# A differential-attention layer on one core: first stacks copied within SBUF, a third result buffer, one value projection moved, weight copies and sums respaced

## The chip, the cores and the metric

The kernel runs on one core of a Trainium2 chip. Five engines work beside each other: TensorE (PE, with its weight loads as PEld), VectorE (DVE), ScalarE (ACT), GpSimd (POOL) and SyncE (SP), which here issues all DMAs and does nothing else. The metric is the device time of one execution in microseconds (us). The kernel before takes 1255.41 us, the median of 3 runs (1253.77 to 1257.96).

## What the reference computes

For two sequences of 1024 tokens with 512 features:

```
q1, k1, q2, k2, v = x @ w.T for five weights, cut into 16 heads of 32 features
attn = softmax(q1 k1^T / sqrt(32)) - lam * softmax(q2 k2^T / sqrt(32))
x = layernorm(x + (attn @ v) @ o_w.T)
w1, w3, w2 -> ternary: s = mean|w|; w = clip(round(w / s), -1, 1) * s
x = layernorm(x + (silu(x @ w1.T) * (x @ w3.T)) @ w2.T)        (hidden size 1365)
```

## The kernel before

**Units.** The attention is cut into 256 units of 128 queries and one head (`UNITS`). Sixteen units make a step (`STEP`): four query tiles of one group of four heads. There are 16 steps; step i takes sequence i // 8, half of its tokens as queries and head group i % 4. In most steps the head is the outer loop, in every fourth step the query tile is.

A unit n works on two score maps (a = 0, 1), one for each softmax. TensorE multiplies the stacks (`scores`, L451: two matmuls of 512 columns for each map, L460), VectorE takes the negative row maximum (L849), ScalarE the exponential with its sum (L675), VectorE the two reciprocals and the factor (L856, L860), GpSimd blends the two maps (L1122, L1125). Three units later TensorE transposes the blend (`flip`, L473) and ScalarE copies it out (L683). Per four units `values` (L497, L505) multiplies with the values in `v_st`.

**Stacks.** Scores need float32 precision from a faster format, so q and k are split into a high and a low part and stacked on 96 partitions: `q_st` holds (high, high, low), `k_st` (high, low, high), for each of four heads of the group. `load_stack` (L1237) fetches one head in six DMAs from a DRAM scratch `qk`.

**Side jobs.** Between its score matmuls TensorE does one side job per unit, half of it in the second half of unit s and half in the first half of unit s + 1; s is the slot. `SLOT` (L136 on) says which: slots 7, 11, 15, ... are value products, others projections (80 jobs `JOBS`, of 512 tokens by 128 features each), and from slot 98 on the output projection and the feed-forward network of one token tile after another. Ahead of unit 0 stand the first `HEAD_JOBS` = 8 projections; job 8 has slot 0, 9 has 1, and so on. The first sequence's 40 jobs end in slot 40. Slots 41 and 42 are empty. The second sequence's jobs begin at slot 44 (`FIRST_X1_SLOT` = 43 and skipping 43), after x of the second sequence was loaded (`load_x`, at unit `X1_LOAD_AT` = 39) and split by ScalarE in units 42 and 43 and by VectorE in 44 to 47.

**From a job's result to a stack.** ScalarE takes the high part from PSUM (`take_hi`, L705), VectorE the low part (`take_lo`, L885), into one of two buffers (p % 2), and SyncE stores both to DRAM (`store_job`, L1210). `take_hi` of job p waits until the stores of job p - 2 have landed. Value jobs have a buffer of their own, `out_v`, with two places as well. Weights come in tiles (`load_w`, L1185), three in a ring, and are split by ScalarE at the end of the units of `W_HI_AT` (tiles 6 and 7 at unit 2) and by GpSimd a unit later.

**The order on SyncE.** SyncE works off one list written out by `sync_program` (L1329). First the weights and x of the head; then for each of the six q and k jobs its store and, one job behind, the first head's part of the stack (`load_first_stack`, L1227), three DMAs of 64 KB that wait for the store to land and read DRAM. Then weight tile 5, the stacks of heads 1, 2, 3 with the stores of the jobs 6 and 7 (values) between them, tile 6. Then unit by unit: the store of the job two slots back, attention results, values of the step (unit 16 i + 5), stacks of the next step (`stack_at`), weights, ternary chunks, and so on. A DMA whose wait is not met holds up all behind it.

**Ternary weights.** The three feed-forward weights are read in 24 chunks of 352 KB to sum them (`sum_chunk`, VectorE, unit 5 + k), the totals are taken at slot `TOTAL_SLOT` = 31, and in 24 more chunks they are compared and rounded (`compare`, `make_ternary`, VectorE, at `tern_at(k)` = 36 + 9 k // 4 and one unit later), and stored to DRAM (`store_ternary`, another unit later; two buffers). The chunk loads go three units ahead. When all projections are done, `load_ffn_weights` (L1300) loads the result at unit `FFN_AT` = 99: three DMAs of 1.4 MB, one behind the other. At unit 101 the values of step 6 are loaded, which the product at slot 103 needs; the first tile's hidden layer is at slot 108, the down projection at 116.

## Time and profile before

| what | value |
|---|---|
| median of the timed runs | 1255.41 us |
| profiled execution, its own time | 1260.25 us |
| its span | 1258.5 us |
| TensorE busy | 1190.6 us, 95% |
| ScalarE busy | 1026.1 us, 82% |
| VectorE busy | 998.3 us, 79% |
| GpSimd busy | 974.9 us, 77% |
| granted TensorE clock, mean | 0.983 |
| DMA: moved, mean rate | 189.97 MB, 151 GB/s |

The page has the busy time of each engine first, then the span in 40 slices (a busy share in tenths per slice, TensorE's clock and the DMA engines' share below), the DMA queues, the chain of waits that ended last, and the costliest groups of instructions. A busy share is a mean over stages. The start, the first sequence, the stretch around unit 100 and the tail have different limits, so the trace was also read by windows and in order of time.

### The profile page before, as it was taken

The page shows a single profiled execution, that of the slowest core. Times are in us where ns is not written, and L with a number is a line of the kernel's source. Part 1 is how long each engine was busy: PE and PEld are TensorE (multiplying, and loading weights), DVE is VectorE, ACT ScalarE, POOL GpSimd, SP SyncE. Part 2 cuts the span into 40 slices and gives each one's busy share as a digit, 9 for nine tenths or more (in the row PEclk, how much of TensorE's full clock was granted, in tenths as well). Part 3 has the DMA queues.
Part 4 walks back from the last instruction along what each step waited for, and adds up shares of the span by engine and source line. Part 5 has one row for each costly group of instructions (what it writes and reads, how often), then busy time and mean ns, then how long its engine had stood idle before and what let it go on. Part 6 is the DMA issues. An engine that isn't in the chain of part 4 may idle for free.

```text
span 1258.5 us, 30570 instructions
## 1 busy us (share of the span) xinstructions
PE 1190.6 (95%) x11482; PEld 952.6 (76%) x11482; DVE 998.3 (79%) x1857; ACT 1026.1 (82%) x2009; POOL 974.9 (77%) x650
## 2 busy tenths in 40 slices
PE   9798999899999999969999999999999999999898
PEld 8586887788777778758788787787787887877653
DVE  3487887797988997758888898898898888888643
ACT  3587888877878888869899899898998998999530
POOL 2577888667887889868889888898888888989332
PEclk9898999999999999979999999999999999999999
DMA  7969896865598686854174453432473534420300
GB/s 242 261 182 256 245 234 205 248 166 162 183 276 262 203 250 184 264 125 107 35 172 122 107 135 86 121 105 62 112 171 94 127 89 116 104 66 17 105 1 34
DMA packets 129810, 189.97 MB, mean 151 GB/s; under 512 B 13120, under 2 KB 70720, under 8 KB 129280
## 3 DMA queue, kind: packets, MB, share of 16 engines
q1 hardware_dynamic: 129664, 188.02, 54.2%
q8 instruction: 92, 1.51, 0.5%
q14 instruction: 54, 0.44, 0.1%
HBM read 133.57 MB, written 54.39 MB: 149 GB/s over the span
## 4 chain that ended last, share of the span: by engine, by line
PE 58%; ACT 18%; issue 8%; DVE 7%; DMA 6%; SPq 2%; ACTq 0%; POOL 0%; POOLq 0%; DVEq 0%
PE psum L447 14%; PE psum L460 13%; PE psum L473 10%; ACT e L675 9%; PE psum L505 7%; ACT mixT L683 5%; PE psum L555 4%; DVE nmax L849 3%; PE psum L618 3%; PE psum L530 3%; DMA qk_parts<-p_out_hi 2%; PE psum L629 2%; DMA v_st<-v_rows 1%; PE psum L542 1%; ACT f_th L735 1%
## 5 line engine op out<-in xcount | busy, mean ns | idle before, releaser
L849 DVE TENSOR_REDUCE nmax<-psum 128x1 f32<-128x1024 f32 x512 | 623.9, 1219 | 139.5 <-PE psum L460 137.1
L675 ACT ACTIVATE e<-psum,nmax 128x1024 f32<-128x1024 f32 x512 | 582.5, 1138 | 82.4 <-DVE nmax L849 78.1
L1125 POOL TENSOR_TENSOR e<-e 128x1024 f32<-128x1024 f32 x254 | 603.4, 2376 | 21.2
L1122 POOL TENSOR_SCALAR e<-e,coef 128x1024 f32<-128x1024 f32 x254 | 284.5, 1120 | 176.4 <-DVE coef L860 173.4
L460 PE MATMUL psum<-k_st,q_st 96*128 96x512 f32 x1024 | 365.1, 438 | 36.9 <-ACT e L675 36.4
L683 ACT ACTIVATE mixT<-psum 128x512 f32<-128x512 f32 x512 | 318.7, 623 | 47.9 <-PE psum L473 45.4
L473 PEld LDWEIGHTS psum<-ident,e 128*128 128x128 f32 x2048 | 259.6, 142 | 70.6 <-issue 2.8
L473 PE MATMUL psum<-ident,e 128*128 128x128 f32 x2048 | 311.6, 275 | 0.7 <-ACT mixT L683 0.7
L460 PEld LDWEIGHTS psum<-k_st,q_st 96*128 96x128 f32 x1024 | 172.6, 194 | 82.3 <-ACT e L675 41.8
L505 PE MATMUL psum<-mixT,v_st 128*32 128x128 f32 x4096 | 140.6, 279 | 6.1 <-DMA v_st<-v_rows 6.1
L505 PEld LDWEIGHTS psum<-mixT,v_st 128*32 128x32 f32 x4096 | 105.9, 111 | 28.3 <-issue 24.2
L675 ACT ACTIVATION_READ_ACCUMULATOR e<-psum,nmax 128x1 f32 x512 | 113.0, 221 | 0.0
L542 PE MATMUL psum<-f_y_hi,f_w 128*128 128x128 f16 x1056 | 102.4, 220 | 7.3 <-DVE o_lo L903 5.6
L542 PE MATMUL psum<-f_y_lo,f_w 128*128 128x128 f16 x1056 | 102.2, 220 | 0.0
L447 PE MATMUL psum<-p_x_hi,p_w_lo 128*128 128x512 f32 x256 | 85.2, 418 | 0.0
L447 PE MATMUL psum<-p_x_hi,p_w_hi 128*128 128x512 f32 x256 | 77.3, 423 | 8.0 <-DVE o_lo L903 7.1
L542 PEld LDWEIGHTS psum<-f_y_hi,f_w 128*128 128x128 f16 x1056 | 74.2, 98 | 12.9 <-DVE o_lo L903 7.9
L447 PE MATMUL psum<-p_x_lo,p_w_hi 128*128 128x512 f32 x256 | 70.7, 398 | 0.0
L542 PEld LDWEIGHTS psum<-f_y_lo,f_w 128*128 128x128 f16 x1056 | 70.0, 98 | 0.0
L891 DVE SCALAR_TENSOR_TENSOR p_out_lo<-psum,p_out_hi 128x512 fp32r<-128x512 f32 x64 | 43.7, 683 | 28.7 <-ACT p_out_hi L713 28.7
L447 PE MATMUL psum<-p_w_raw,p_x_raw 128*128 128x128 f32 x512 | 62.1, 276 | 1.1 <-DVE o_lo L903 1.0
L447 PEld LDWEIGHTS psum<-p_w_raw,p_x_raw 128*128 128x128 f32 x512 | 59.5, 192 | 1.7 <-DVE o_lo L903 1.6
(116 smaller groups left out, 1268.4 us busy)
## 6 DMA issues: line engine op xcount, KB each, us to landing
k_st<-qk_parts SPq DMA_DIRECT2D x189, 256.0 KB, 5.1
q_st<-qk_parts SPq DMA_DIRECT2D x189, 128.0 KB, 3.0
q_raw<-in_wff SPq DMA_DIRECT2D x48, 352.0 KB, 4.3
qk_parts<-p_out_lo SPq DMA_DIRECT2D x64, 256.0 KB, 2.6
qk_parts<-p_out_hi SPq DMA_DIRECT2D x64, 256.0 KB, 3.3
p_w_raw<-in_w SPq DMA_DIRECT2D x40, 256.0 KB, 5.7
v_st<-v_rows SPq DMA_DIRECT2D x16, 512.0 KB, 5.6
w_ternary<-q_tern SPq DMA_DIRECT2D x24, 176.0 KB, 5.2
```

The lines of the kernel that those rows point to most:

```text
L447: last = nc.tensor.matmul(dst, stationary, moving, start=start, stop=stop)
L460: last = nc.tensor.matmul(score_bank[a][:, kb, :], q_st[:, h, a, q * P:(q + 1) * P], k_st[:, h, a, kb * 512:(kb + 1) * 512], start=True, s ...
L473: last = nc.tensor.transpose(flip_bank[t][:, c * P:(c + 1) * P], e[:, n % E_RING, 0, (4 * t + c) * P:(4 * t + c + 1) * P], ident[:])
L505: last = nc.tensor.matmul(pv_bank[k * DH:(k + 1) * DH, :], v_st[:, c, h * DH:(h + 1) * DH], mixT[:, (G * qn + k) % T_RING, c, :], start=c ...
L542: last = nc.tensor.matmul(side_bank(s)[:, m * 256 + f * P:m * 256 + (f + 1) * P], ffn.w13[:, m, c, (2 * g + f) * P:(2 * g + f + 1) * P], y ...
L555: last = nc.tensor.matmul(side_bank(s), gp[:, f, :], ffn.w2[:, f, :], start=f == 0 and gp is ffn.g_hi, stop=f == FC - 1 and gp is ffn.g_lo)
L675: nc.scalar.activation(e[:, n % E_RING, a, :], score_bank[a].rearrange("p b k -> p (b k)"), ACT.Exp, bias=nmax[:, a, n % 2:n % 2 + 1], acc ...
L683: nc.scalar.activation(mixT[:, n % T_RING, 4 * t:4 * t + 4, :], flip_bank[t].rearrange("p (c q) -> p c q", q=P), ACT.Copy).then_inc(evacua ...
L849: nc.vector.tensor_reduce(nmax[:, a, n % 2:n % 2 + 1], score_bank[a], axis=AX.XY, op=ALU.max, negate=True).then_inc(maxed[a], 1)
L891: nc.vector.scalar_tensor_tensor(proj.out_lo[:, p % 2, :], bank, SCORE_SCALE if m % 2 == 0 else 1.0, proj.out_hi[:, p % 2, :].bitcast(F32) ...
L1122: nc.gpsimd.tensor_scalar(e[:, n % E_RING, 1, :], e[:, n % E_RING, 1, :], coef[:, n % SUMS:n % SUMS + 1], 1.0, ALU.mult, ALU.mult).then_in ...
L1125: nc.gpsimd.tensor_tensor(e[:, n % E_RING, 0, :], e[:, n % E_RING, 0, :], e[:, n % E_RING, 1, :], ALU.add).then_inc(blended_pool, 1)
```

## The change

Five things change.

1. `load_first_stack` becomes `copy_first_stack`: the first head's stack parts are copied by DMA from the result buffers in SBUF, before the store of the same job, and wait only for VectorE's part. Each job's copies have a semaphore of their own. The first scores wait for them, and so does `take_hi` before it reuses the buffer.
2. The result buffers become three (`OUT_RING`), and `take_hi` of job p waits for the stores of job p - 3. `out_v` is gone: value jobs use the same buffers.
3. `HEAD_JOBS` is 7: job 7, a value projection, goes to slot 0, and each later job of the first sequence to the next free slot; the last one goes to slot 41. What hangs on slots moves with it: stack loads of step 1 to units 13, 14, 15, 16 (before 12, 13, 14, 16), of step 2 to 26, 27, 28, 32 (25, 26, 28, 32), of step 3 to 40, 41, 44, 48 (38, 40, 44, 48), the load of the second x to unit 40, splits of tiles 6 and 7 to unit 3, and weight loads up to unit 31. From slot 44 on projections stand as before.
4. Sums begin at unit 13 and not 5, totals stand at slot 39, and ternary pieces at 44 + 15 k // 8; the last one is at 87 as before. Two pieces now sometimes stand in neighbouring units (44 and 45, 59 and 60, 74 and 75), and `compare` waits until the piece before it is made, as both use one buffer.
5. The three feed-forward weight copies are issued at units 99, 102 and 105.

```diff
-HEAD_JOBS = 8
+OUT_RING = 3
+HEAD_JOBS = 7
-TOTAL_SLOT = 31
+TOTAL_SLOT = 39
@@ class Projections
-        self.out_hi = sb("p_out_hi", [P, 2, 512], F32R)
-        self.out_lo = sb("p_out_lo", [P, 2, 512], F32R)
-        self.out_v = sb("p_out_v", [P, 2, 512], F32)
+        self.out_hi = sb("p_out_hi", [P, OUT_RING, 512], F32R)
+        self.out_lo = sb("p_out_lo", [P, OUT_RING, 512], F32R)
@@ def scores
         if n == 0:
-            pe.wait_ge(stack0_in[a], 144)
+            for p in range(6):
+                if JOBS[p][2] // 2 == a:
+                    pe.wait_ge(stack0_in[p], 48)
@@ def take_hi
-        if p >= 2:
-            act.wait_ge(stored[p % 2], 32 * (p // 2))
+        if p >= OUT_RING:
+            act.wait_ge(stored[p % OUT_RING], 32 * (p // OUT_RING))
+        if OUT_RING <= p < OUT_RING + 6:
+            act.wait_ge(stack0_in[p - OUT_RING], 48)
@@ def compare
+        if k:
+            dve.wait_ge(ternary, k)
@@
-    def load_first_stack(sp, p):
+    def copy_first_stack(sp, p):
...
-        sp.wait_ge(stored[p % 2], 32 * (p // 2 + 1))
+        sp.wait_ge(got_lo, p + 1)
         for slot, lo in enumerate(parts):
-            sp.dma_start(stack[slot * DH:(slot + 1) * DH, 0, a, tokens].bitcast(F32), qk[0, m, lo, 0:DH, tokens]).then_inc(stack0_in[a], 16)
+            stage = proj.out_lo if lo else proj.out_hi
+            sp.dma_start(stack[slot * DH:(slot + 1) * DH, 0, a, tb * 512:(tb + 1) * 512].bitcast(F32),
+                         stage[0:DH, p % OUT_RING, :].bitcast(F32)).then_inc(stack0_in[p], 16)
@@
-    def load_ffn_weights(sp):
-        sp.wait_ge(product, len(JOBS))
...
+    def load_ffn_weights(sp, k):
+
+        if k == 0:
+            sp.wait_ge(product, len(JOBS))
+            for r in range(OUT_RING):
+                sp.wait_ge(stored[r], 32 * len(range(r, len(JOBS), OUT_RING)))
+        if k < 2:
+            sp.dma_start(ffn.w13[:, k].rearrange("p c f -> p (c f)"), wq[2 - k]).then_inc(w13_in, 16)
+        else:
+            sp.dma_start(ffn.w2[:].rearrange("p c d -> p (c d)"), wq[0]).then_inc(w2_in, 16)
@@ def sync_program
         for p in range(6):
+            copy_first_stack(sp, p)
             store_job(sp, p)
-            if p:
-                load_first_stack(sp, p - 1)
-        load_first_stack(sp, 5)
         load_w(sp, 5)
-        for h in range(1, G):
-            load_stack(sp, 0, h)
-            if h < 3:
-                store_job(sp, 5 + h)
+        load_stack(sp, 0, 1)
+        store_job(sp, 6)
+        load_stack(sp, 0, 2)
+        load_stack(sp, 0, 3)
         load_w(sp, 6)
...
-            if u == FFN_AT:
-                load_ffn_weights(sp)
+            for k in range(3):
+                if u == FFN_AT + 3 * k:
+                    load_ffn_weights(sp, k)
@@
 def sum_at(k):
-    return 5 + k
+    return 13 + k
 def tern_at(k):
-    return TOTAL_SLOT + 5 + 9 * k // 4
+    return TOTAL_SLOT + 5 + 15 * k // 8
```

## Rows read from the trace of the kernel before

**Rows 1.** The page: busy us (share) xinstructions; a DMA issue with KB, us to landing

```profile
PE 1190.6 (95%) x11482; PEld 952.6 (76%) x11482; DVE 998.3 (79%) x1857; ACT 1026.1 (82%) x2009; POOL 974.9 (77%) x650
...
v_st<-v_rows SPq DMA_DIRECT2D x16, 512.0 KB, 5.6
```

**Rows 2.** The chain of waits, in order of time: start us, us, what

```profile
65.44 0.47 PE psum L460 x2
65.91 0.44 PE psum L473 x4
66.35 1.40 PE psum L447 x6
...
75.55 1.01 PE psum L505 x32
...
84.43 1.79 PE psum L447 x16
```

**Rows 3.** Windows: us, busy us of each engine (instructions), TensorE clock, DMA share, GB/s

```profile
31.90:55.90 24.00, 16.99 (x70) 12.65 (x68) 11.72 (x17) 12.03 (x22) 13.99 (x9) 0.90 1.00 262
...
63.00:114.20 51.20, 51.20 (x437) 43.01 (x435) 42.49 (x71) 42.75 (x80) 39.24 (x24) 1.00 0.74 198
114.20:125.80 11.60, 6.90 (x55) 5.31 (x52) 5.21 (x10) 6.31 (x13) 5.96 (x4) 0.71 1.05 312
...
372.20:378.90 6.70, 4.47 (x78) 3.25 (x76) 3.54 (x6) 3.10 (x7) 5.17 (x4) 0.98 1.05 382
531.60:538.80 7.20, 4.68 (x25) 3.20 (x25) 5.38 (x10) 7.20 (x15) 7.03 (x5) 1.00 1.04 243
538.80:552.90 14.10, 8.02 (x80) 5.85 (x80) 3.56 (x9) 5.01 (x9) 5.54 (x5) 0.52 0.87 191
```

**Rows 4.** Timeline of TensorE: start, us, instructions merged [idle before <-releaser]

```profile
24.88 7.30 PE L447 MATMUL psum<-p_w_raw,p_x_raw 128*128 128x128 f32 x64
...
33.13 0.73 PE L460 MATMUL psum<-k_st,q_st 96*128 96x512 f32 x2 [0.48 <-DMA q_st<-qk_parts]
...
55.89 1.19 PE L460 MATMUL psum<-k_st,q_st 96*128 96x512 f32 x2 [4.57 <-ACT e L675]
...
244.69 0.73 PE L460 MATMUL psum<-k_st,q_st 96*128 96x512 f32 x2 [1.43 <-ACT e L675]
...
546.79 1.94 PE L505 MATMUL psum<-mixT,v_st 128*32 128x128 f32 x32 [6.08 <-DMA v_st<-v_rows]
```

**Rows 5.** Timeline of ScalarE, where it waited for a transfer

```profile
26.01 0.60 ACT L713 ACTIVATE p_out_hi<-psum 128x512 fp32r<-128x512 f32 x1 [3.05 <-DMA qk_parts<-p_out_hi]
...
52.89 1.28 ACT L702 ACTIVATE p_w_hi<-p_w_raw 128x512 fp32r<-128x512 f32 x2 [4.24 <-DMA p_w_raw<-in_w]
...
119.14 0.60 ACT L713 ACTIVATE p_out_hi<-psum 128x512 fp32r<-128x512 f32 x1 [5.87 <-DMA qk_parts<-p_out_hi]
...
376.68 0.60 ACT L713 ACTIVATE p_out_hi<-psum 128x512 fp32r<-128x512 f32 x1 [3.60 <-DMA qk_parts<-p_out_hi]
```

**Rows 6.** Timeline of SyncE's queue: DMAs as they are issued

```profile
30.32 1.23 SPq L1235 DMA_DIRECT2D q_st<-qk_parts  x3
...
42.97 0.93 SPq L1192 DMA_DIRECT2D p_w_raw<-in_w  x2
...
528.32 0.38 SPq L1254 DMA_DIRECT2D v_st<-v_rows  x1
```

**Rows 7.** DMA issues of three stretches (12 to 30, 107.3 to 108, 528 to 529)

```profile
k_st<-qk_parts SPq DMA_DIRECT2D x12, 64.0 KB, 2.3
...
qk_parts<-p_out_hi SPq DMA_DIRECT2D x1, 256.0 KB, 11.6
...
v_st<-v_rows SPq DMA_DIRECT2D x1, 512.0 KB, 18.3
```

**Rows 8.** Line 1208, the load of the second x: us to landing

```profile
DMA to landing us min/median/max: 6.4/8.6/9.8
```

**Rows 9.** Timeline of VectorE around 251 us

```profile
251.74 0.95 DVE L983 SCALAR_TENSOR_TENSOR q_tern<-q_raw,half,q_below 128x704 f16<-128x704 f32 x1 [3.09 <-DMA w_ternary<-q_tern]
```

## What the change was predicted to do

> **What bounds the kernel now.** I read the page's busy table first: TensorE is busy 1190.6 us of a span of 1258.5 [rows 1]. Then the chain of waits. In its even stretches it runs on TensorE alone: a half unit of attention is two score matmuls and four transposes (0.47 + 0.44 us in the chain), and half a projection beside them is 1.40 us [rows 2]. That is 2.3 us, so a unit that carries a projection takes 4.6 us. Half a value projection takes 1.79 us and half a value product 1.01 us [rows 2], so their units take 5.4 and some 4.2 us (with three small transposes). Third came the windows [rows 3]: over 51.2 us from 63.0 on TensorE is busy all the time at full clock. The time above that pace sits in a few stretches. From 31.9 to 55.9 us there are four units in 24.0 us, where four at 4.6 would take 18.4. From 114.2 to 125.8 one unit takes 11.6. From 372.2 to 378.9 one takes 6.7. From 538.8 to 552.9 one takes 14.1, with clock 0.52. Fourth, for each stretch I looked up in the timelines who waited for what, and how long the transfer took to land [rows 4 to 9]. In all of them a transfer is late, and the DMA share is 0.87 to 1.05 [rows 3]. The change touches all of these places, so I price it place by place. Everything outside them runs as before.
>
> All sums are made against the profiled execution, which took 1260.25 us (span 1258.5, 1.75 lies around it). The median of the three timed runs is 1255.41, so 4.8 us is taken off at the end.
>
> **Start, units 0 to 4.** The eight jobs ahead of unit 0 become seven. The two value jobs take 7.30 us as one piece of 64 matmuls [rows 4]. One less takes away half, 3.6 us, so TensorE is free for unit 0 at about 28.4 instead of 31.9. Are the stacks there? Before, job 5's result was taken from PSUM late: ScalarE waited 3.05 us for a store of job 3, since there were two buffers [rows 5]. With three it waits for job 2's, issued over 5 us earlier, so it takes the result at about 25.1 and VectorE is done at about 26.4. SyncE issues as many DMAs for each job as before (three for the stack, two for the store). Now the three are issued behind the result itself, 26.4 to 27.8. Before, they had to wait for the store to land and were issued from 30.32 [rows 6]. What a copy within SBUF takes no row shows. The nearest is the same 64 KB from DRAM, 2.3 us to landing [rows 7]. I take 2.3, between 1 (less latency without DRAM) and 5 (two readers on one partition range), and the copies are in at about 29.7. Unit 0's second half starts then, not at 33.13 [rows 4]. The Trainium skill, page "DMA: Bandwidth & Descriptors", section "Anatomy of one DMA", puts the fixed part of a transfer at about 2.0 us and gives most of it to the confirmation of the write. By it a copy into SBUF still costs about 2.15 us (estimate), which would leave this step as it is.
>
> But this gain of 3.5 us does not reach unit 5 by itself. The next thing late is weight tile 6: issued at 42.97 [rows 6], split by ScalarE at 52.89 after standing 4.24 us for it [rows 5], so some 9.9 us to landing, and TensorE stands 4.57 us [rows 4]. In that time the DMA share is 1.00 [rows 3], so the tile lands when the queue is worked off. In front of it stand three stack loads (1.1 MB each), one weight tile and the stores of both value jobs. Now the stacks are issued about 1.2 us earlier (they wait for job 5's store to land, near 31, before the first at 32.2, behind the copies of 30.32 [rows 6]), and one value store goes behind the weights, 1.0 us at the 262 GB/s of that window [rows 3]. So the tile lands near 50.5 instead of 52.9 (2.2 us from these two, rounded up for the stack copies that no longer read DRAM). The split of tiles 6 and 7 was moved from the end of unit 2 to the end of unit 3. So one more unit is finished when the engines stop here: the work left at 50.5 is one unit (4.6) smaller, and it goes on 2.4 earlier, in sum 7.0. The time from the wake-up to full clock stays. The chunk loads that used to follow here (three of 352 KB by unit 4) are gone from this stretch, so nothing larger stands behind the tile. Bounds: 4.6 if the tile lands no sooner, 11.5 if nothing is late (unit 5 at 28.4 + 5 x 4.6 = 51.4 instead of 63.0, from where the window at full pace begins [rows 3]). I take 7.0.
>
> **Unit 16.** ScalarE waits 5.87 us up to 119.14 for the store of the result two jobs earlier. That wait is [rows 5]; the store was issued at 107.43 and landed 11.6 us later, behind the next group's stack loads [rows 7]. With three buffers it waits for the result three jobs back: three units or 13.8 us from issue to need. 11.6 fits, with 2 us to spare; the window's loss is 11.6 - 4.6 = 7.0 us. The four stack loads now stand in units 13, 14, 15, 16 instead of 12, 13, 14, 16, a little closer, and with TensorE no longer stopped the queue has less time. I leave 1 us of the wait standing: 6.0, bounds 2.5 and 7.2.
>
> **Slots 41 to 48.** The job taken from the head pushes all jobs of the first batch one slot on, and fills slot 41, which was empty. Filling it costs two halves of 1.40 us, less what TensorE idled there without a job, 1.43 us in one half alone [rows 4]: 1.1 to 1.4, I take 1.1. The totals move from slot 31 to 39; the small VectorE operations of the totals delay the next job once in either place: 0. The load of the second x is issued one unit later and now right behind a stack load. Its parts took 6.4 to 9.8 us to land [rows 8], and they are needed 2 units after the issue, some 8 us; before there were 3. I put 1.5 on that (0 to 4). VectorE's 3.09 us wait up to 251.74 for a ternary store [rows 9] goes, as ternary work now starts at unit 44. ScalarE was busy splitting x at the same time, so I count 1.4 of it. At unit 44 the ternary work meets VectorE's split of x: one make is 0.95 us [rows 9], a compare no more, some 1.5 us in units 44 and 45, of which I count 0.8 as units with value jobs have slack. Sum -2.0; bounds +1.4 and -5. The sums of chunks only change places, in units that TensorE bounds at 4.6.
>
> **Units 60 to 69.** The third buffer removes ScalarE's wait of 3.60 us up to 376.68 [rows 5]; the unit's loss is 6.7 - 4.6 = 2.1, and I count 1.8. Ternary pieces come every 1.9 units instead of 2.25. Where two stand side by side (59, 60) a store has two units from issue to need, in a stretch with four stack loads. I put 1.0 on it. Sum +0.8; bounds -3 and +3.5. The added wait of a compare for the last ternary is on the same engine's own earlier instruction: nothing.
>
> **Unit 104.** The three feed-forward weight copies (1.4 MB each) were issued together at unit 99, and the value load of 528.32 [rows 6] behind them took 18.3 us [rows 7]; the median of all 16 value loads is 5.6 [rows 1]. TensorE stood 6.08 us for it [rows 4]. Spaced over units 99, 102 and 105, one copy is in front of it, and it lands in about 8 us, at 536 of the old scale, 4 before its need at 540.7. The second copy is needed at slot 108, the third at 116, and both have over 20 us. Tile 1's loads, behind the second, are needed three units later. So all idle time goes: 6.1. The rest of the loss, 14.1 - 4.2 - 6.1 = 3.8, is the lower clock (0.52 in this window, 1.2 GHz) [rows 3]. The clock was falling before the stop: TensorE was busy 4.68 of the 7.20 us ahead [rows 3], since these units have no side job, and that stays. I give back 1.4 of it: 7.5; bounds 5 and 9.9. The Trainium skill, "TensorE: Matmul & The Clock Gate", section "What's actually happening", has in its table the low clock for an idle engine. By that alone the unit, no longer idle, would run at full clock and give back 9.9, as in (b) below; here the row shows the fall at a partly busy engine, so I stay below.
>
> **Sum.** 7.0 + 6.0 - 2.0 + 0.8 + 7.5 = 19.3 us. 1260.25 - 19.3 = 1241 for a profiled execution, 1236 for the median.
>
> **Rivals** (times are medians, 1255.4 less the gain).
> (a) The queue stays the bound. The DMA share is near 1 in the start and around unit 16, and hardly a byte is taken away there. Then the waits that go come back a unit or two later as weight or stack waits: start 4.6, unit 16 2.5, the rest as above: 13.4, time 1242. For it: the share of 1.05 in 114.2 to 125.8 [rows 3]. Against: the landings of 11.6 fit three units.
> (b) Everything fits: the tile lands early enough, the clock stays up at 104: 9 + 7 - 1 + 2 + 9.9 = 27, time 1228.5. Against it: TensorE is busy only 65% of the time ahead of 538.8 [rows 3].
> (c) Only the feed-forward spacing works; the head's gain is eaten by weight tile 6 landing later, behind the early copies: 3 + 2.5 - 4 - 1 + 7.5 = 8, time 1247.5.
> (d) Slower: chunk loads now run to unit 33, beside the second group's stack loads (26 to 28), and x beside the third's. If landings there pass 13.8 us, three units, the third buffer no longer covers them and each of the two groups and units 61 to 69 stops as unit 16 did, 7 us and the clock each. With the gain of (c) it needs four such stops: 8 - 28 = -20, time 1275. The x parts landed in 6.4 to 9.8 us [rows 8] and even unit 16's store in 11.6 [rows 7], so it is unlikely.
>
> **Chances.** Forecast, gain 16 to 23: 0.52. (a) 0.18, (b) 0.12, (c) 0.11, (d) and other losses 0.05, and 0.02 that all cancels. Under 0.3% (3.8 us) this kernel's timing can't tell a change from none. Range: from (b)'s middle to (c): 1227 to 1247. Faster 0.91, same 0.04, slower 0.05.
>
> **What would show it.** Right: unit 0's first score matmul near 28.4, its second half near 29.7; weight tile 6's split near 50.5 and 3 to 5 us of ScalarE idle before it; no wait over 1.5 us of a projection's result for a store anywhere; value load at unit 101 landing within 9 us and no idle before the value product; a clock below 1 for some 4 us around there. Wrong: ScalarE or TensorE waits for weights in units 5 or 17 to 19; a wait for x above 3 us near unit 42; VectorE waiting for ternary stores near unit 63; the window around unit 104 still over 9 us.

## The result, and the profile after

The changed kernel takes 1247.5 us (median of 4 runs, 1244.2 to 1249.6) beside 1255.6 for the one before: ratio 0.993, interval 0.9907 to 0.9953. It was measured once more on another chip:

> The changed kernel itself, beside the next three on one chip. Theory A: the median gain over before is 8 to 10 us, not the 16 between the two profiled executions, as before's profiled one had a long stop at unit 103: 0.993. Rival B: the gain is 13 us or more with more runs.

This gave 1245.8 us beside 1256.5, ratio 0.9916 (0.9898 to 0.9934). So the gain is 8 to 10.6 us, where 19.3 were forecast. The first time lies half a microsecond above the upper end of the range, the second within it, 1.2 us from its end. The profiled execution of after took 1244.2 us, the shortest of its four, and that of before 1260.25, longer than any of the timed ones beside it. Their difference of 16 us is up to twice the gain of the medians, which matters for every sum below.

The page of after: busy us (share) and instructions, the granted TensorE clock in 40 slices, the value loads with KB and us to landing. It answers to [rows 1].

```profile
PE 1181.4 (95%) x11482; PEld 945.5 (76%) x11482; DVE 1002.4 (81%) x1857; ACT 1024.3 (82%) x2009; POOL 975.0 (78%) x650
...
PEclk9899999999999999999999999999999999999999
...
v_st<-v_rows SPq DMA_DIRECT2D x16, 512.0 KB, 5.7
```

Windows of after, in the columns of [rows 3]:

```profile
28.00:48.20 20.20, 17.11 (x89) 14.58 (x88) 12.13 (x18) 11.92 (x22) 9.82 (x7) 0.92 0.93 236
48.20:64.60 16.40, 12.22 (x50) 9.62 (x49) 7.08 (x13) 9.27 (x17) 11.40 (x7) 0.79 0.82 245
...
111.20:115.80 4.60, 4.60 (x56) 3.70 (x53) 4.53 (x10) 4.29 (x10) 3.50 (x3) 1.00 1.02 282
...
528.00:531.50 3.50, 1.97 (x13) 1.27 (x11) 2.67 (x4) 3.50 (x8) 3.42 (x3) 1.00 1.05 323
531.50:538.50 7.00, 6.59 (x92) 5.09 (x92) 4.57 (x10) 6.68 (x14) 6.79 (x4) 1.00 1.05 299
248.60:257.20 8.60, 5.62 (x45) 5.12 (x44) 8.10 (x13) 4.96 (x11) 5.32 (x4) 1.00 0.95 221
```

The window from 111.2 is unit 16: 4.6 us at full clock with a DMA share still at 1.02, where it took 11.6 before. The window from 531.5 holds units 103 and 104: 7.0 us, where the two took 16.6. Both stops went, as forecast. The first two windows are units 0 to 5, whose loss is mostly still there. The last is unit 45, which now takes 8.6 us instead of 6.7. TensorE is busy 5.62 of them, VectorE 8.10.

TensorE's timeline of after, as in [rows 4]:

```profile
28.00 0.71 PE L462 MATMUL psum<-k_st,q_st 96*128 96x512 f32 x2
31.80 0.74 PE L462 MATMUL psum<-k_st,q_st 96*128 96x512 f32 x2 [3.09 <-DMA q_st<-p_out_lo]
...
57.15 1.22 PE L462 MATMUL psum<-k_st,q_st 96*128 96x512 f32 x2 [4.17 <-ACT e L677]
...
255.43 2.05 PE L447 MATMUL psum<-p_w_raw,p_x_raw 128*128 128x128 f32 x16 [2.98 <-DVE o_lo L907]
```

ScalarE's timeline of after, where it waited for a transfer, as in [rows 5]:

```profile
26.16 0.60 ACT L717 ACTIVATE p_out_hi<-psum 128x512 fp32r<-128x512 f32 x1 [3.57 <-DMA qk_parts<-p_out_hi]
...
52.79 0.63 ACT L704 ACTIVATE p_w_hi<-p_w_raw 128x512 fp32r<-128x512 f32 x1 [3.75 <-DMA p_w_raw<-in_w]
54.89 0.63 ACT L704 ACTIVATE p_w_hi<-p_w_raw 128x512 fp32r<-128x512 f32 x1 [1.47 <-DMA p_w_raw<-in_w]
```

SyncE's queue of after, one job and the weight tiles, as in [rows 6]:

```profile
21.99 0.51 SPq L1241 DMA_DIRECT2D k_st<-p_out_hi  x1
22.55 0.60 SPq L1241 DMA_DIRECT2D k_st<-p_out_lo  x1
23.19 0.59 SPq L1241 DMA_DIRECT2D k_st<-p_out_hi  x1
23.82 1.12 SPq L1221 DMA_DIRECT2D qk_parts<-p_out_lo  x1
...
31.37 0.45 SPq L1198 DMA_DIRECT2D p_w_raw<-in_w  x1
...
43.09 0.90 SPq L1198 DMA_DIRECT2D p_w_raw<-in_w  x2
```

The first scores start at 28.0 us (forecast 28.4), 3.9 earlier than before. Their second half waits 3.09 us for the stack's last part and starts at 31.8 (forecast 29.7). Weight tile 6 is issued at 43.09 us, before at 42.97 [rows 6], and split at 52.79, before at 52.89 [rows 5]. The first stack load for head 1 is issued at 33.62 us, before at 32.20. That is where the start's gain ends.

To place the rest I took a unit's time from its first score matmul to the next unit's. The lead of after over before grows to 3.0 us at unit 6 and 10.0 at unit 17. It falls to 8.4 at unit 21, is 9.6 at unit 36 and 5.7 at unit 82. Unit 68, where ScalarE had waited for a store [rows 5], gives 3.3 back to it in between. At unit 103 it is still 5.7, at unit 105 it is 15.3, and it is 16.1 at the end. So between units 41 and 82 the lead falls by 3.6 us in sum, and by 7 without what unit 68 gives back, where the forecast had -2.0 + 0.8.

A second profile of the kernel before (execution of 1256.0 us) tells what was chance in the first:

> The kernel before, unchanged, for a second profile of it. Theory A: the two stops that the prediction priced vary from one execution to the next: unit 16 again about 11.5 us, but units 103 and 104 together nearer 12 than 16.6 us, in a profiled execution of about 1256 us instead of 1260.25. Rival B: they are as large as in the first profile, 11.6 and 16.6 us, and the 4.8 us between the profiled execution and the median lie elsewhere.

Its time came out as 1258.2 us beside 1257.5 for the same kernel, ratio 1.0002. TensorE's timeline of this second execution:

```profile
543.75 1.94 PE L505 MATMUL psum<-mixT,v_st 128*32 128x128 f32 x32 [4.03 <-DMA v_st<-v_rows]
```

Unit 16 took 11.9 us again. Units 103 and 104 took 9.35 + 4.55 = 13.9 us instead of 16.6, and the stop for the value load was 4.03 us, not 6.08 [rows 4]. Theory A named 12, rival B 16.6; it is in between. Beside this execution the lead of after is 2.4 us at unit 6, 9.8 at unit 17, 4.8 at unit 82 and 11.8 at the end (spans 1254.2 and 1242.4).

### The profile page after: what moved, and what is told of

Same layout as the page of the kernel before. It is cut to its first block, busy times and chain, and to the rows that moved or that the text cites. A ratio compares the mean times of both kernels' runs of the same rounds, so it can differ in the third digit from the quotient of the medians.

```text
span 1242.4 us, 30626 instructions
## 1 busy us (share of the span) xinstructions
PE 1181.4 (95%) x11482; PEld 945.5 (76%) x11482; DVE 1002.4 (81%) x1857; ACT 1024.3 (82%) x2009; POOL 975.0 (78%) x650
## 4 chain that ended last, share of the span: by engine, by line
PE 51%; ACT 19%; DVE 11%; issue 10%; DMA 5%; SPq 4%; ACTq 0%; POOL 0%; POOLq 0%; DVEq 0%
PE psum L462 11%; PE psum L447 11%; ACT e L677 10%; PE psum L475 9%; PE psum L507 6%; ACT mixT L685 5%; DVE nmax L853 5%; PE psum L557 4%; PE psum L620 3%; PE psum L532 3%; DMA q_raw<-in_wff 2%; SPq L1254 2%; DVE q_tern L989 2%; PE psum L631 2%; PE psum L544 1%
## 5 line engine op out<-in xcount | busy, mean ns | idle before, releaser
L507 PE MATMUL psum<-mixT,v_st 128*32 128x128 f32 x4096 | 138.1, 276 | 0.0
L447 PEld LDWEIGHTS psum<-p_x_hi,p_w_hi 128*128 128x128 f32 x256 | 43.9, 189 | 19.8 <-DVE o_lo L907 11.6
```

The lines of the kernel that those rows point to most:

```text
L447: last = nc.tensor.matmul(dst, stationary, moving, start=start, stop=stop)
L507: last = nc.tensor.matmul(pv_bank[k * DH:(k + 1) * DH, :], v_st[:, c, h * DH:(h + 1) * DH], mixT[:, (G * qn + k) % T_RING, c, :], start=c ...
```

## Experiments

Each ratio is to the kernel before, timed beside it on the same chip. The medians of before there were 1256.5 to 1257.7.

### The parts by themselves

The kernel before with only the third result buffer:

```diff
-        self.out_hi = sb("p_out_hi", [P, 2, 512], F32R)
-        self.out_v = sb("p_out_v", [P, 2, 512], F32)
+        self.out_hi = sb("p_out_hi", [P, OUT_RING, 512], F32R)   # OUT_RING = 3, the same for out_lo
```

> The kernel before with three result buffers and nothing else of the change (value jobs share them). Theory A: the third buffer alone removes ScalarE's waits for a store at unit 16 and near unit 68, as in the trace of after, where unit 16 takes 4.6 us instead of 11.6 and unit 68 5.2 instead of 8.5: about 9 us faster, 1247, and no wait of p_out_hi for a store over 1.5 us after unit 5. Rival B: the DMA queue is the bound there, the wait comes back at a weight or a stack one or two units later: 2 us faster, 1253.5.

Measured: 1252.1 us, ratio 0.9959 (0.9945 to 0.9973), a gain of 5.6, midway between theory A's 9 and rival B's 2. Both waits for a store are gone, as theory A says: unit 16 takes 4.57 us, 7 less, and unit 68 takes 5.2 instead of 8.5. Part comes back, as rival B says, though later than it named: units 20 and 21 take 6.47 and 6.26 instead of 4.6 each. VectorE's timeline there:

```profile
137.54 0.89 DVE L956 TENSOR_REDUCE part<-q_raw 128x1 f32<-128x704 f32 x1 [2.09 <-DMA q_raw<-in_wff]
```

A sum over a piece of feed-forward weight stands in VectorE's queue, its data come late, and the maximum of the next scores is behind it. Ahead of unit 16 the DMA engines are as full as before. That the work now reaches unit 20 before they have caught up is the likely reason; no run here separates it. The changed kernel has the same (its unit 20 takes 6.28 us, VectorE waiting 2.49 for such a piece). At the start the third buffer alone loses: this kernel splits tile 6 at 54.85 us instead of 52.89 and reaches unit 6 some 2 us after the kernel before.

The kernel before with only the three feed-forward copies spaced:

```diff
-            if u == FFN_AT:
-                load_ffn_weights(sp)
+            for k in range(3):
+                if u == FFN_AT + 3 * k:
+                    load_ffn_weights(sp, k)
```

> The kernel before with the three feed-forward weight copies at units 99, 102 and 105 and nothing else. Theory A: the value load of unit 101 lands within 9 us, the unit that took 11.4 us (pair 103 to 104) takes 3.7 and the next one 3.3: 9 to 10 us faster, 1246. Rival B: part of that stop was of this one profiled execution (it took 1260.25 where the timed runs have a median of 1255.4), and in the timed runs the spacing is worth 5 us: 1250.5.

Measured: 1251.7 us, ratio 0.9954 (0.9939 to 0.9969), a gain of 5.9, so rival B again. Its window over units 103 and 104:

```profile
536.80:545.40 8.60, 8.19 (x92) 6.18 (x92) 4.58 (x10) 6.84 (x14) 6.83 (x4) 0.80 1.05 276
```

It is 8.6 us where the two profiles of before had 16.6 and 13.9. The stop for the value load is gone, at a DMA share that is still 1.05. The clock is at 0.80 here, so it fell although the engine did not stop for the load. Against the first profile this is worth 8.0 us and against the second 5.3; the medians say 5.9.

### The head

The changed kernel with the first stacks read back from DRAM as before, three buffers and seven jobs kept:

```diff
-                         stage[0:DH, p % OUT_RING, :].bitcast(F32)).then_inc(stack0_in[p], 16)
+                         qk[0, m, lo, 0:DH, tb * 512:(tb + 1) * 512]).then_inc(stack0_in[p], 16)
```

> The changed kernel with the first head's stacks read back from DRAM in the order of before (store of the job, then the stack of the job ahead of it); three buffers, seven head jobs and all spacing stay. Theory A: SyncE pays 0.59 us for each of the 18 copies within SBUF against 0.43 us for one from DRAM, five DMAs take it 2.96 us a job where TensorE makes one in 2.72, so it is the head's bound in the changed kernel. Through DRAM each job costs it 2.2 us: ScalarE's wait of 3.57 us at job 5 is under 1, the first stack load is issued near 32.0 instead of 33.6, tile 6 is split 1 to 2 us sooner, and the time is 1 to 2 us below the changed kernel, 1246. Rival B: the longer way through DRAM decides: unit 0's second half at 33.5 instead of 31.8, time 1.5 us above, 1249.

Measured: 1244.5 us, ratio 0.9904 (0.9882 to 0.9926). That is no slower than the changed kernel (0.9930 and 0.9916): the copies within SBUF brought nothing that the timing shows. Theory A's time is right, but not its path: the second half of unit 0 starts at 34.01 us, later than the 31.80 of after, and tile 6 is split at 54.80, no sooner. Source rows of the copies in after, and of the loads from DRAM in before (ns min/median/max of one issue on SyncE, then landing):

```profile
L1241 SPq DMA_DIRECT2D k_st<-p_out_hi x8: 512/590/607, 13.0 to 26.6; - x8
L1241 SPq DMA_DIRECT2D q_st<-p_out_hi x4: 512/558/598, 16.1 to 29.0; - x4
...
DMA to landing us min/median/max: 2.0/2.1/3.6
```

```profile
L1235 SPq DMA_DIRECT2D k_st<-qk_parts x12: 318/434/461, 16.4 to 29.2; - x12
...
DMA to landing us min/median/max: 1.8/2.3/3.2
```

Landing is 2.1 us, near the 2.3 forecast. The estimate of 2.15 us that the prediction drew from the Trainium skill (page "DMA: Bandwidth & Descriptors", section "Anatomy of one DMA") is near it as well; the section's figures are those of transfers issued by GpSimd, where these are issued by SyncE. But one issue costs SyncE 0.59 us instead of 0.43. The job in the fence above ends with its next store, issued from 23.82: from one job's first copy (21.99) to that of the next (25.46) SyncE is busy 3.5 us, and 2.95 us for the job ahead of it (19.04 to 21.99), where TensorE makes one in 2.7. SyncE falls behind: job 5's low part is ready at 27.5 us, and its first copy is issued at 28.42.

The next kernel takes the copies off SyncE. ScalarE writes the high part into the stack and VectorE the low part. It was run on two bases, one with the copies of weights at a pace that skips every fourth unit, and one at the old pace (both below):

```diff
+            for slot in first_slots(p, 0):
+                nc.scalar.activation(first_part(p, slot), proj.out_hi[0:DH, p % OUT_RING, :].bitcast(F32), ACT.Copy)...
+            for slot in first_slots(p, 1):
+                nc.vector.tensor_copy(first_part(p, slot), proj.out_lo[0:DH, p % OUT_RING, :].bitcast(F32))...
-            copy_first_stack(sp, p)
             store_job(sp, p)
```

> As c_avoid, and the first head's stacks are written by ScalarE (two copies of 32 partitions of the high part) and VectorE (one of the low part) instead of 18 DMAs. Theory A: SyncE is the head's bound in the changed kernel (2.96 us a job with the copies); with two DMAs a job it keeps pace, the store of job 5 is issued near 26.5, the first stack load near 29.5 instead of 33.6, tile 6 is issued near 39.5 instead of 43.1 and split 3 us earlier, and TensorE does not wait 3 us for the second half of unit 0: 3 to 4 us below c_avoid, 1229. Rival B: the stack loads are bound by the DMA engines and tile 6 lands at 52.8 as in all kernels so far (52.9, 54.9, 52.8): only the wait of unit 0 is gone and it is waited out at unit 4: within 1 us of c_avoid.

> The changed kernel with the totals, sums and copies of weights at the places they had before, and with the first head's stacks written by ScalarE (two copies of 64x512 a job where the high part is wanted twice, one otherwise) and by VectorE, in place of SyncE's 18 copies. Theory A: the copies' issues on SyncE (0.59 us each, 2.96 us a job against TensorE's 2.72) hold the head, so taking them away brings 3 us beside the kernel with the old pace alone (ratio to before 0.986), as it did between the two kernels that keep the copies clear of every fourth unit (0.991 to 0.9885): 1236.5 us, ratio 0.983, and the seventh tile of the key weights split some 2 us earlier. Rival B: unit 4 still waits for the clock or for that tile, so what unit 0 gains is given back: 1239.5, ratio 0.986.

Measured: 1242.7 us, ratio 0.9885 (0.9863 to 0.9906), beside 0.9909 (0.9888 to 0.9931) for its base; and 1237.3 us, ratio 0.9842 (0.9829 to 0.9855), beside 0.9857 and 0.9851 for its base. Both lean to a gain of 1 to 3 us and neither proves it. The traces show what the copies held up. TensorE's timeline of the first of the two, then SyncE's and ScalarE's:

```profile
28.45 1.18 PE L462 MATMUL psum<-k_st,q_st 96*128 96x512 f32 x4
```

```profile
38.94 0.91 SPq L1213 DMA_DIRECT2D p_w_raw<-in_w  x2
```

```profile
48.63 0.63 ACT L704 ACTIVATE p_w_hi<-p_w_raw 128x512 fp32r<-128x512 f32 x1 [3.29 <-DMA p_w_raw<-in_w]
```

Both halves of unit 0 now run as one piece (x4), with no wait for a stack. Tile 6 is issued at 38.94 us (43.09 in after) and split at 48.63 (52.79). It is still nearly 10 us from issue to split and ScalarE still waits 3.29 us for it, so the DMA engines hold it as before, only earlier. This kernel reaches unit 6 2.8 us before its base, and the other one 2.2 and 2.6 us before its two. So the copies on SyncE held the start by some 2.5 us. Part of that is lost again: unit 21 takes 6.29 us in the second kernel, 4.69 in its base.

The old pace with eight jobs ahead of unit 0 again:

```diff
-HEAD_JOBS = 7
+HEAD_JOBS = 8
         load_stack(sp, 0, 2)
+        store_job(sp, 7)
         load_stack(sp, 0, 3)
```

> The kernel with the old pace (ratio 0.986) with one more change undone: eight projections ahead of unit 0 again, and the second value projection's store between the stacks of heads 2 and 3. Theory A: the eighth projection's 2.7 us of TensorE ahead of unit 0 is all added, and its four 64 KB stores go in front of the fourth stack: 2 to 3 us slower, ratio 0.988 (1242). Rival B: unit 0 waits for its first stacks anyway and the projection fits in front of them, and unit 5 is rid of it: same, ratio 0.986 (1239.5).

Measured: 1246.8 us, ratio 0.9921 (0.9909 to 0.9933), 8 us slower than its base where theory A said 2 to 3. ScalarE's timeline:

```profile
54.76 1.27 ACT L704 ACTIVATE p_w_hi<-p_w_raw 128x512 fp32r<-128x512 f32 x2 [10.60 <-DMA p_w_raw<-in_w]
```

The first scores start at 31.8 us, 3.7 later, where theory A had 2.7. The rest is this wait of 10.6 us for weight tile 6, which makes unit 3 take 14.5 us. So the projection taken out of the head is what is worth something there, and tile 6 decides how much.

Why is tile 6 late? SyncE reaches it late, as above, and it waits in the DMA engines for some 10 us. The order of the loads bears on the second. The units run by heads in this step: 0 to 3 read head 0's stack, 4 to 7 head 1's, 8 to 11 head 2's, 12 to 15 head 3's. Yet the stacks of heads 2 and 3 are issued ahead of tile 6, which is needed for unit 4. Three kernels move tile 6 ahead of both (before, changed, and the one whose stacks the engines write):

```diff
-        load_stack(sp, 0, 2)
-        load_stack(sp, 0, 3)
         load_w(sp, 6)
+        load_stack(sp, 0, 2)
         for u in range(END):
+            if u == 4:
+                load_stack(sp, 0, 3)
```

> The changed kernel with the load of the key weights' seventh tile moved ahead of the stacks of heads 2 and 3 in SyncE's order, and head 3's stack from unit 4 on. Theory A: the tile waits in the DMA engines behind these stacks (their busy share is 0.98 to 1.09 from 35 to 55 us), so it now lands some 6 us earlier, the 4.2 us stop of TensorE at 48 to 52 us goes, and the kernel gains 4 us: 1241.5 us, ratio to before 0.988. Rival B: the next tiles, which need the ring freed, or heads 1 and 2's stacks are late in its place: within 1 us of the changed kernel's 0.992.

> The kernel with the old pace and the first stacks written by ScalarE and VectorE (ratio 0.984) with the same move of the seventh tile. Theory A: its unit 4 (9.3 us) falls to about 5, and the whole head runs at TensorE's pace: 1232.5 us, ratio 0.980. Rival B: another late landing takes its place: 1236.5, ratio 0.9835.

> The kernel before with the same move of the seventh tile ahead of the stacks of heads 2 and 3. Theory A: the same shortage bounds the start of the kernel before, where TensorE stands 6 us before unit 4 for this tile: 5 us faster, 1252.5, ratio 0.996. Rival B: SyncE's issues or the eighth projection bound it, so no change: ratio 1.000.

Measured: the changed kernel goes to 1241.9 us, ratio 0.9885 (0.9864 to 0.9905). The one with engine-written stacks goes to 1231.2 us, ratio 0.9791 (0.9769 to 0.9813), from 0.9842. The kernel before stays, 1257.3 us, ratio 1.0001 (0.9988 to 1.0014). Windows of 5 us, first after, then after with the tile moved:

```profile
50.00:55.00 5.00, 2.98 (x15) 2.10 (x14) 1.80 (x6) 0.74 (x2) 4.59 (x4) 1.00 1.04 315
55.00:60.00 5.00, 2.85 (x9) 2.36 (x10) 2.14 (x4) 4.91 (x10) 1.53 (x3) 0.62 0.75 259
```

```profile
50.00:55.00 5.00, 5.00 (x29) 4.16 (x28) 3.92 (x8) 4.82 (x11) 4.31 (x3) 1.00 1.07 355
55.00:60.00 5.00, 5.00 (x27) 4.13 (x26) 3.67 (x6) 4.38 (x8) 4.92 (x5) 1.00 1.01 229
```

ScalarE's timeline of the latter:

```profile
49.95 1.14 ACT L704 ACTIVATE p_w_hi<-p_w_raw 128x512 fp32r<-128x512 f32 x2
```

The DMA share is at or above 1 in all four rows but one. The same bytes go through, but now the tile that the next unit needs goes first. It is split at 49.95 us without a wait. TensorE never stops from 50 to 60 us, and its clock stays at 1.00 (2.4 GHz) where it had fallen to 0.62 after the stop. At unit 6 this kernel is 6.1 us ahead of the changed one. In the kernel before, units 3 and 4 get shorter too (7.6 and 4.7 us, from 10.1 and 7.1). Then unit 7 takes 9.4 us, by a wait of ScalarE:

```profile
71.91 0.60 ACT L713 ACTIVATE p_out_hi<-psum 128x512 fp32r<-128x512 f32 x1 [3.63 <-DMA qk_parts<-p_out_hi]
```

With two result buffers the store behind the delayed stacks is the next thing late. So theory A held for the two kernels with three buffers. For the one before rival B has the time but not the reason: its unit 4 was bound by the tile too (unit 6 comes 3.5 to 4.1 us sooner), and the wait for a result buffer took that back. That the third buffer is what lets the order of the loads pay is inferred from this wait; the kernel before with both was not run.

### The pace of sums and copies

The changed kernel with the sums, totals and copies of weights at their old places:

```diff
-TOTAL_SLOT = 39
+TOTAL_SLOT = 31
-    return 13 + k
+    return 5 + k
-    return TOTAL_SLOT + 5 + 15 * k // 8
+    return TOTAL_SLOT + 5 + 9 * k // 4
```

> The changed kernel with sums, totals and ternary pieces at the units of before (sums from unit 5, totals at slot 31, pieces at 36 + 9k//4). Theory A: the closer pieces cost what the trace of after shows in waits of TensorE for the bank's low part (3.0 us at unit 45, and 0.6 to 1.1 us more than before at units 61, 65, 73 and 81) and for a ternary store near unit 69: with the old pace the time is 4 us lower, 1243.5. Rival B: the sums from unit 5 put three chunk loads back into the start's full queue and pieces at 36 to 42 back beside the load of the second x, which cost as much as the closer pieces: no difference, 1247.5, or 1 to 2 us slower.

> The changed kernel with the old places of totals, sums and copies of weights once more, on the chip of the others. Theory A: the first head's copies on SyncE cost it 2 us beside the kernel in which ScalarE and VectorE write the stacks, so ratio 0.986. Rival B: they cost nothing, since the start is bound by the DMA engines in either: ratio 0.984.

Measured: 1239.4 us, ratio 0.9857 (0.9836 to 0.9877), and in the repeat 1238.7 us, ratio 0.9851 (0.9831 to 0.9872). By the ratios that is 7 to 10 us faster than the changed kernel, twice what theory A said; respacing them was a loss. As to what the repeat was to tell, theory A's 0.986 and rival B's 0.984 both lie in its interval. In the next one only the pace of the copies is the changed kernel's, sums and totals stay at their old places:

```diff
-TOTAL_SLOT = 39
+TOTAL_SLOT = 31
-    return 13 + k
+    return 5 + k
     return TOTAL_SLOT + 5 + 15 * k // 8
```

> The changed kernel with sums from unit 5 and totals at slot 31 as before, but the copies of weights still at the changed kernel's pace of 15/8 units, so from unit 36 to 79 instead of 44 to 87. Theory A: the close pace costs the 6 us between units 41 and 82 (a copy's 2 us of VectorE falls more often in a unit that also evicts and splits), so this is like the changed kernel: ratio to before 0.9915 (1246). Rival B: the later sums and totals cost it (the copies then share units 44 and 45 with the first y tiles and the making of o_lo), so this is like the kernel with the whole old pace: ratio 0.986 (1239). Unit 45 tells as well: 8.6 us by neither, since no copy starts there in this one; about 6 us by B.

Measured: 1245.2 us, ratio 0.9909 (0.9886 to 0.9931). Theory A, then: the close pace alone costs 0.0055 of the time, 7 us. Unit 45 took 9.3 us. (The expectation overlooked that a copy starts in unit 45 here too. But so does one at the old pace, where the unit takes 5.97.)

The other two change the pace in other ways: every second unit from 44 on, and two copies in each four units, never in a unit whose number is one above a multiple of four.

```diff
-    return TOTAL_SLOT + 5 + 15 * k // 8
+    return TOTAL_SLOT + 5 + 2 * k
```

> The changed kernel with ternary pieces at 44 + 2k: two units apart and never side by side, the last at 90. Theory A: what costs in the changed kernel is a make and a compare that meet in one unit or a long make in the units 1 mod 4, where TensorE needs the low part of the value product two slots on; here only compares fall on even units and only makes on odd ones, so unit 45 keeps a make (0.9 us less than now) and all units 1 mod 4 from 49 to 89 have one: 3 us below the changed kernel. Rival B: it is the DMA traffic of the ternary chunks that starts at 41 beside the load of the second x: no difference from the changed kernel.

```diff
-    return TOTAL_SLOT + 5 + 15 * k // 8
+    return TOTAL_SLOT + 3 + 4 * (k // 2) + k % 2        # TOTAL_SLOT 31, sums at 5 + k
```

> The changed kernel with the sums and totals of before and the ternary pieces at 34, 35, 38, 39, 42, ... 79 (34 + 4(k//2) + k%2), so that compare and make stand in units 2, 3 and 0 mod 4 and never in 1 mod 4. Theory A: VectorE's piece of 0.6 to 1.1 us ahead of the low part of the value product is what holds TensorE 7.3 us in all over units 57 to 85 (eight waits); without it those units take 4.6: 7 us below the same kernel with the old pieces (a_oldpace, 0.9857), ratio to before 0.980, 1232.5. Rival B: the work only moves to the units 3 mod 4 with a compare and a make together, and the score maxima behind it wait: no gain over 0.9857.

Measured: 1246.9 us, ratio 0.9924 (0.9907 to 0.9941), and 1245.7 us, ratio 0.9909 (0.9888 to 0.9931). Neither is better than 15/8; my theory that only the collision with one unit in four costs anything failed by 13 us. One copy in 1.9 or 2.0 units costs some 7 us, one in 2.25 does not. What the second kernel lost instead is a late transfer. Its VectorE waited for the store of an earlier copy in unit 45, which took 10.6 us, and again 2.43 us in unit 68 (7.3 us):

```profile
249.90 0.95 DVE L989 SCALAR_TENSOR_TENSOR q_tern<-q_raw,half,q_below 128x704 f16<-128x704 f32 x1 [2.20 <-DMA w_ternary<-q_tern]
```

VectorE of after enters unit 45 late as well, by a wait for a piece of weights. Its timeline:

```profile
247.76 0.59 DVE L982 TENSOR_SCALAR q_below<-q_raw,half 128x704 f16<-128x704 f32 x1 [1.04 <-DMA q_raw<-in_wff]
```

How VectorE becomes the bound from there is in the chain of waits of after over unit 45:

```profile
250.17 1.12 DVE nmax L853
251.29 2.07 DVE p_x_lo L886
253.36 0.87 DVE q_tern L989
...
254.83 0.17 DVE factors L860
...
255.02 0.15 DVE coef L864
255.18 0.21 DVE o_lo L907
...
255.43 2.05 PE psum L447 x16
```

TensorE's next projection waits for o_lo, the last in a row of VectorE's work that holds a split of x and a copy of weights. The split takes 2.15 us here. The timeline of VectorE in the kernel with the old pace has the same instruction in the same unit:

```profile
250.05 1.23 DVE L886 TENSOR_TENSOR p_x_lo<-p_x_raw,p_x_hi 128x1024 fp32r<-128x1024 f32 x1
```

GpSimd's timeline of after tells the difference:

```profile
249.92 2.36 POOL L1131 TENSOR_TENSOR e<-e 128x1024 f32<-128x1024 f32 x1
```

In after the split starts at 251.21 us, while GpSimd combines two tiles until 252.28, and it ends 1.1 us after that, about its time alone. In the other kernel GpSimd's instruction had just ended. The Trainium skill, page "SBUF — State Buffer", section "SBUF: two separate sides", says that a VectorE instruction with two SBUF inputs and a GpSimd instruction that reads SBUF lock each other out of a shared port pair for the whole instruction; these durations agree.

VectorE over units 60 to 81, grouped by line (busy us, mean ns), first after in 111.9 us, then the old pace in 108.1 us:

```profile
L989 DVE SCALAR_TENSOR_TENSOR q_tern<-q_raw,half,q_below 128x704 f16<-128x704 f32 x12 | 22.5, 1874 | 1.5 <-DMA w_ternary<-q_tern 1.5
L982 DVE TENSOR_SCALAR q_below<-q_raw,half 128x704 f16<-128x704 f32 x12 | 12.4, 1034 | 0.2
```

```profile
L989 DVE SCALAR_TENSOR_TENSOR q_tern<-q_raw,half,q_below 128x704 f16<-128x704 f32 x9 | 14.2, 1583 | 0.0
L982 DVE TENSOR_SCALAR q_below<-q_raw,half 128x704 f16<-128x704 f32 x10 | 13.1, 1311 | 1.9 <-DMA q_raw<-in_wff 1.9
```

The 45 maxima take the same (54.7 and 54.8 us). The copies take 34.9 us instead of 27.3, as there are more of them in these units. It is their number and not their length: one copy, compare and make together, takes 2.91 us in after and 2.89 at the old pace, though one make in after takes 1.87 us on average, twice its shortest 0.94. In all VectorE is busy 106.1 of 111.9 us in after (95%) and 99.7 of 108.1 at the old pace (92%).

Nor does the length explain the loss elsewhere. The kernel with only the close pace loses the same 7 us, and its 24 copies take VectorE 55.3 us, less than the 57.3 at the old pace. All copies, first the close pace alone, then the old pace:

```profile
L989 DVE SCALAR_TENSOR_TENSOR q_tern<-q_raw,half,q_below 128x704 f16<-128x704 f32 x24 | 32.2, 1340 | 3.7 <-DMA w_ternary<-q_tern 3.7
L982 DVE TENSOR_SCALAR q_below<-q_raw,half 128x704 f16<-128x704 f32 x24 | 23.1, 964 | 0.3
```

```profile
L989 DVE SCALAR_TENSOR_TENSOR q_tern<-q_raw,half,q_below 128x704 f16<-128x704 f32 x24 | 33.2, 1382 | 0.0
L982 DVE TENSOR_SCALAR q_below<-q_raw,half 128x704 f16<-128x704 f32 x24 | 24.1, 1005 | 1.9 <-DMA q_raw<-in_wff 1.9
```

The close pace waits 3.7 us for stores, the old pace not at all. In all eight profiles at a closer pace VectorE waited 0.85 to 2.20 us for a copy's load or store in unit 44 or 45, and unit 45 took 8.3 to 10.6 us. In the four at the old pace with seven head jobs it waited for none there, and the unit took 5.96 or 5.97.

## Why the prediction was wrong

Its steps, each beside what was measured.

**Start: 7.0 forecast, about 4 measured.** The seven kernels that have the changed head as it is, with the tile where it was, reach unit 6 at 60.9 to 64.8 us (mean 63.3); the kernel before reached it at 67.0, 67.2 and 67.6 in three profiles that have its head. In the two profiles of after itself the gain is 2.3 to 3.0. The first scores were right (28.0 beside 28.4). The first failing step is "SyncE issues as many DMAs for each job as before": the number was right, and the price of 0.59 us for each was not asked for. The second half came at 31.8 instead of 29.7, and with the copies off SyncE it followed the first at once. The second failing step follows from it: "Now the stacks are issued about 1.2 us earlier". They were issued 1.4 us later (33.62 beside 32.20), so the tile did not land "near 50.5" but was split at 52.79; without the copies on SyncE it was split at 48.63 and 50.89. The prediction did name the queue as the bound of this tile. The two kernels with the tile moved confirm that, and show that the order of the loads was what to look at as much as their bytes. The gain that did come is the second half of its step: one more unit is finished before the stop.

**Unit 16: 6.0 forecast.** The unit itself gave 7.0, as the landing of 11.6 us fitted three units. But 1.7 us (3.6 with the buffer alone, and 2.3 with the old pace) came back at units 20 and 21, where a chunk of weights is late. In the second profile of after 4.0 came back. So 3.0 to 5.3 us of the 6.0 were left, within the bounds of the term but below it, by the mechanism of rival (a): waits that go come back some units later. (The 5.6 us of the third buffer by itself hold unit 68's 3.3 and a loss at the start as well.)

**Slots 41 to 48 and units 60 to 69: -2.0 + 0.8 forecast, -4 to -6 measured over units 41 to 81** (both profiles of after beside both of before). With the start, this is the step that cost the sum most. Units 41 to 45 alone gave -1.0 to -1.7, near the -2.0, but for another reason than the one priced. Units 61 to 69 gave from 0.3 to -2.2, units 46 to 60 some -0.5 and units 70 to 81 -1.6 to -2.3, and on the last two the prediction put nothing ("Everything outside them runs as before"). It priced a copy of weights in units 44 and 45 at "some 1.5 us", of which 0.8 counted, and 1.0 for a late store. It never added up VectorE's load over a stretch of units. The measured price is 7 us, by the comparison of 15/8 with 9/4 alone. The 1.4 us for VectorE's wait at 251.74 [rows 9] goes by either pace. The wait for the second x, priced at 1.5, did not come: what TensorE waits for in unit 45 is VectorE. That the number for slots 41 to 48 is near is luck.

**Unit 104: 7.5 forecast, 5.9 measured** by the edit alone. The value load is in time in every kernel that spaces the copies. The clock is not settled by the one profile of after: in its window from 531.5 us it stays at 1.00, but the second profile of after has 0.79 over these units, and they take 8.1 us instead of 7.0. Of the twelve other profiles with spaced copies three stay at 1.00 and nine have 0.78 to 0.80. So the prediction's account, that the clock falls at a partly busy engine even without the stop, holds in ten of these fourteen profiles, and rival (b)'s full clock in four. The size is off since the stop of 6.08 us was that of one execution; the next had 4.03. Taking 4.8 us off for the median corrected the total as if it were the same for both kernels, but part of it was this stop, which the change removes.

**The sum.** With the old pace the changed kernel gains 18.3 and 18.8 us in two measurements, near the 19.3 forecast, but by misses that cancel. Its lead over the second profile of before grows by 4.3 us up to unit 6, by 7.4 in units 6 to 16, falls by 2.4 in units 17 to 21, grows by 1.2 in units 41 to 45, by 2.2 in units 61 to 69 and by 6.9 in units 103 and 104, and is 18.8 at the end. So without the respacing the start falls 3 us short of its term and slots 41 to 48 give 3 us more than theirs. The respacing then takes 7 to 10. Rival (c), 1247.5 us, has the right time and the wrong reason: it let the head's gain be lost to the tile (some was) and slots 41 to 48 lose 4, but the third buffer kept more than its 2.5.

What is open: by which path the close pace costs 7 us, and why 2.0 units a copy costs as much as 1.9 while 2.25 costs nothing, since the number of copies is the same in the end. That the pace is the cause is shown by two kernels that differ in it alone. VectorE's load in units 60 to 81, its late start into unit 45 by a load or a store, and the overlap with GpSimd in unit 45 are all in the traces; their shares are not separated. A kernel that changes the overlap alone, or gives the copies a third store buffer at the close pace, was not run. How much of the 2.5 us that SyncE's copies cost at unit 6 reaches the end of the kernel is not settled either.

The best kernel here has the changed kernel's three buffers, seven jobs and feed-forward spacing, the old places of sums and copies, the first stacks written by ScalarE and VectorE, and tile 6 ahead of the stacks of heads 2 and 3: 1231.2 us beside 1257.5, ratio 0.979.

## What to carry to other kernels

When work is only moved or respaced, add up the load of each engine over the units it moves into. Here VectorE was 92% busy at the old pace of the copies and 95% at the new one, where late loads and stores of the copies also began to stop it, and the step cost 7 us. Where the DMA share stands at 1, ask which of the queued transfers is needed first: putting one 256 KB tile ahead of stacks that are due four and eight units later gained 4 to 6 us, as much as the change gained at the start. Where an engine issues transfers, price each issue by its source as well as counting them. And price a stall by at least two profiled executions before summing, since the same stop took 6.08 us in one execution of the kernel before and 4.03 in the next.

## What was not expected of the hardware

An issue of a 64 KB copy from SBUF to SBUF took SyncE 0.59 us (median) where the same 64 KB from DRAM took 0.43, while both landed in 2.1 to 2.3 us. A VectorE instruction with two large SBUF inputs took up to twice its time alone (2.15 beside 1.22 us for 128x1024, 1.87 on average beside 0.94 for 128x704) when it started while a GpSimd instruction was running. And TensorE's clock, which in after fell to 0.62 (between its two levels of 1.2 and 2.4 GHz) in the window behind the stop of 4.2 us, stayed at 1.00 there when the stop was avoided, which adds to what the avoided wait gives.
